# Involution kernel: the second weight product of a block placed between two gathers on TensorE

## What was changed

In a TensorE step, `weights(s, par, 1)` (the tap weights of rows 2 and 3 of block s) was issued after both gathers of block s - 1. It is now issued between the gather of row 2 and that of row 3. The instructions are the same ones, and every wait in the three functions stays as it was.

```diff
                     if before:
                         gather_last(s - 1, 1 - par, 2)
                         gather(s - 1, 1 - par, 2)
+                    weights(s, par, 1)
+                    if before:
                         gather_last(s - 1, 1 - par, 3)
                         gather(s - 1, 1 - par, 3)
-                    weights(s, par, 1)
                     if nxt2:
                         y_of(s + 2, par)
                     if nxt:
```

## The computation

```python
def _L0_conv_ref(x, w1, b1, wd, bd, w2, b2):     # B, C, H, W = 8, 256, 128, 128; K = 3; G = 16; GC = 16
    y = jnp.einsum('oc,bchw->bohw', w1, x) + b1[None, :, None, None]           # 256 -> 64 channels
    y = jax.lax.conv_general_dilated(y, wd, ..., feature_group_count=CR) + bd  # 3x3 depthwise
    w = jnp.einsum('oc,bchw->bohw', w2, y) + b2[None, :, None, None]           # 64 -> 9 taps x 16 groups
    w = w.reshape(B, G, K, K, H, W)
    ...
    for kh in range(K):
        for kw in range(K):
            out = out + xp[:, :, :, kh:kh + H, kw:kw + W] * w[:, :, kh, kw][:, :, None, :, :]
    return out.reshape(B, C, H, W)
...
x = x + _L0_conv_ref(_gn(x), ...)      # group norm, involution, residual
x = x + _L1_conv_ref(_gn(x), ...)      # group norm, linear attention, residual
```

## Where the time went without the edit

| | before |
|---|---|
| time, median of 3 (lowest to highest) | 6508.54 us (6506.11 to 6511.02) |
| time of the profiled execution | 6509.88 us |
| span in its profile | 6507.7 us |
| mean granted clock of TensorE | 0.987 |
| TensorE matmuls busy | 6107.0 us, 94% |
| VectorE busy | 5453.0 us, 84% |
| ScalarE busy | 4662.0 us, 72% |
| GpSimd busy | 3236.8 us, 50% |

### Its profile

One profiled execution on the slowest core, in us unless ns is written; L12 is line 12 of the kernel. 1 busy time (PEld: TensorE's weight loads), 2 busy tenths in 40 slices (PEclk: granted clock), 3 DMA queues, 4 the chain that ended last, 5 costly groups with the idle time before them and its releaser, 6 DMA issues.

```text
span 6507.7 us, 145677 instructions
## 1 busy us (share of the span) xinstructions
PE 6107.0 (94%) x42804; PEld 5085.2 (78%) x42804; DVE 5453.0 (84%) x8356; ACT 4662.0 (72%) x9729; POOL 3236.8 (50%) x2564
## 2 busy tenths in 40 slices
PE   4999999999999999999999999899999999999999
PEld 3878778787787877878778786787877878778786
DVE  7998789887898868988689886898878988789875
ACT  3766877668776687766877669676696766967668
POOL 3970359603686036950369504794047930479304
PEclk9999999999999999999999999999999999999999
DMA  3002630027300272002720128101280012800125
GB/s 113 0 13 74 212 127 0 19 74 226 108 0 24 74 241 88 0 29 73 253 71 0 33 81 261 52 0 38 78 279 33 0 43 88 280 17 0 47 86 181
DMA packets 494902, 555.72 MB, mean 85 GB/s; under 512 B 26004, under 2 KB 291608, under 8 KB 494744
## 3 DMA queue, kind: packets, MB, share of 16 engines
q1 hardware_dynamic: 489032, 542.74, 26.2%
q10 hardware_dynamic: 5712, 11.01, 0.5%
HBM read 273.94 MB, written 268.70 MB: 83 GB/s over the span
## 4 chain that ended last, share of the span: by engine, by line
PE 67%; POOL 13%; DVE 10%; issue 5%; ACT 1%; DVEq 1%; DMA 1%; POOLq 1%; ACTq 0%; SPq 0%
PE ps L1160 14%; POOL place L393 11%; PE ps L1142 10%; PE ps L1182 10%; PE ps L1219 7%; DVE arena L782 7%; PE ps L1071 6%; PE ps L1043 6%; PE ps L1230 3%; PE ps L1150 3%; PE ps L1063 3%; POOL place L397 2%; PE ps L1022 2%; PE ps L1031 2%; DVE arena L802 1%
## 5 line engine op out<-in xcount | busy, mean ns | idle before, releaser
L782 DVE TENSOR_TENSOR arena<-ps,arena 128x512 f32<-128x512 f32 (+2 forms) x2304 | 2399.9, 1096 | 237.5 <-PE ps L1063 235.4
L393 POOL TENSOR_TENSOR place<-arena 128x768 f32<-128x768 f32 x1024 | 1868.8, 1825 | 400.7 <-DVE arena L782 380.3
L417 POOL TENSOR_TENSOR arena<-arena 128x512 f32<-128x512 f32 x512 | 641.3, 1274 | 2711.8 <-ACT arena L588 2711.8
L1160 PE MATMUL ps<-arena 128*128 128x257 f32 x4096 | 1008.8, 389 | 14.4 <-DVE arena L867 14.4
L1071 PE MATMUL ps<-turns,place 128*128 128x128 f32 x6144 | 861.9, 277 | 162.2 <-POOL place L397 152.4
L1071 PEld LDWEIGHTS ps<-turns,place 128*128 128x128 f32 x6144 | 693.5, 141 | 232.9 <-POOL place L397 232.9
L1160 PEld LDWEIGHTS ps<-arena 128*128 128x128 f32 x4096 | 735.0, 189 | 124.8 <-DVE arena L867 20.3
L397 POOL TENSOR_TENSOR place<-place,arena 128x256 f32<-128x256 f32 x1024 | 748.6, 731 | 147.1
L1142 PE MATMUL ps<-wk_parts,arena 128*128 128x256 f16 x6144 | 754.9, 273 | 3.1 <-DVE arena L852 3.1
L506 ACT ACTIVATE arena<-arena 128x512 f32<-128x512 f32 x512 | 323.8, 632 | 574.1 <-DVE arena L860 574.1
L1142 PEld LDWEIGHTS ps<-wk_parts,arena 128*128 128x128 f16 x6144 | 599.8, 98 | 144.0 <-DVE arena L852 13.2
(11 more groups left out here) (134 smaller groups left out, 10135.7 us busy)
## 6 DMA issues: line engine op xcount, KB each, us to landing
x_store<-arena SPq DMA_DIRECT2D x512, 256.0 KB, 2.3
out_dram<-X SPq DMA_DIRECT2D x256, 512.0 KB, 3.3
X<-x_in SPq DMA_DIRECT2D x235, 512.0 KB, 4.4
arena<-x_store SPq DMA_DIRECT2D x384, 256.0 KB, 3.1
place<-x_store SPq DMA_DIRECT2D x128, 256.0 KB, 3.7
arena<-x_in ACTq DMA_DIRECT2D x21, 512.0 KB, 5.1
X<-arena SPq DMA_DIRECT2D x21, 512.0 KB, 3.6
place<-wv_in SPq DMA_DIRECT2D x8, 256.0 KB, 2.8
```

Source lines behind the costliest of these rows:

```text
L393: ins = nc.gpsimd.tensor_tensor(sums[:, r % 2, :, :], prod[:, r, 0:KW, :], prod[:, r, 2 * KW:TAPS, :], ALU.add)
L417: nc.gpsimd.tensor_tensor(q_sb[:, par, h, :], q_sb[:, par, h, :], q_act[:, par, h, :], ALU.add).then_inc(q_ready, 1)
L782: return nc.vector.tensor_tensor(taps[:, rows, kws, :].rearrange("p h k (g c) -> p h k g c", c=GC), weight[:, r % 2, rows, kws, :].unsquee ...
L1160: ins = mm(ps[:, KX_BANK + h, 0:XO], k_sb[:, par, t, h * P:(h + 1) * P], xt_sb[:, par, t, :], start=(first(u, 1) and t == 0), stop=(isinst ...
```

## On the chip

New time over old: 0.9861, so faster.

| | before | after |
|---|---|---|
| median of 4 runs each | 6509.78 us | 6419.17 us (6416.43 to 6422.65) |
| ratio, 95% interval | | 0.9861 (0.9844 to 0.9878) |
| profiled execution | 6509.88 us | 6416.43 us |
| span in its profile | 6507.7 us | 6414.2 us |
| mean granted clock of TensorE | 0.987 | 0.986 |

The change saves 90.6 us, 1.4%. The work is unchanged (busy time of matmuls 6107.0 us before, 6110.5 us after), and so is the granted clock.

A forecast was written before the change was run, and what follows sets the result against it. It took a 22.51 us loop of waits through GpSimd, TensorE and VectorE as the bound, no engine alone. Saving 0.7 us in each of 124 laps gives 87 us, so 6421 us, 1.3% faster; range 6395 to 6465 us.

The forecast's parts named there:

- The loop, and the hole that takes the work: GpSimd to TensorE to VectorE and back, 22.51 us per two steps; 0.79 us of weights move into TensorE's 0.83 us hole.
- In the other step TensorE has no such hole, so the swap only changes the order there: Step of the pair without the 0.83 us idle before the gather of row 3: claimed only a changed order there.
- The size of a lap's saving: 0.79 us of weights less about 0.1 us for a late gather: 0.7 us a lap, 87 us over 124 laps.
- The way to the other side, a late gather of row 3 that holds up ScalarE and GpSimd: Gather of row 3 0.79 us later every step, delaying ScalarE and GpSimd: 50 us lost, about 6558 us; slower 0.04.

## Review

### Why the prediction was right in its number, and where its reading was wrong

**The main cause of the outcome.** The weights of rows 2 and 3 stood right behind the gather that waits for GpSimd's last sum, in a loop of waits that goes from this late gather through TensorE to the next block's first weights, to VectorE, to GpSimd and back after two steps; one round of it is called a lap here. Put ahead of that gather, they fill a hole in which TensorE was idle (0.83 us in odd steps). The lap fell from 22.51 to 21.71 us, 0.80 us for 0.79 us of weights, and the kernel from 6509.78 to 6419.17 us.

**The loop, and the hole that takes the work: right.** The prediction saw the loop through the three engines, with 0.79 us of weights in it, and moved them into the hole. The forecast was 6421 us. That VectorE does not need those weights sooner was shown by another kernel: with the weights of rows 2 and 3 back in their old place and only the next block's first transpose (0.44 us) moved into the hole, the lap fell by 0.43 us and the time by 46 us, from 6504.95 to 6459.11 us. VectorE's wait for weights, which fell from 235.4 to 137.5 us, is a result: it is the wait for a block's first weights, and these come sooner because the lap is shorter.

**"In the other step TensorE has no such hole, so the swap only changes the order there": wrong.** This would mean that the swap in odd steps alone brings everything. It brought 14.8 us of the 90.6 (6494.66 us), the swap in even steps alone 2.4 us, which is within the uncertainty. The hole is not a property of the odd step. There are two such loops side by side, one through the late gathers of odd steps and one through those of even steps, and the slower one sets the pace; the chain of waits before showed only that one (lap 22.51 us). A sign of the other stood in the timeline before: in even steps, too, the weight loads of the late gather waited for GpSimd (0.32 us), and VectorE waited 0.35 us for the first weights behind it. The other was, as far as the next kernel tells, just 0.06 us shorter: with the odd steps relieved, the lap was 22.45 us and TensorE's hole of 0.92 us had moved into the even step. The change gains 0.80 us a lap only because it shortens both. The forecast counted one saving for every lap, and the edit happened to be made in every step; that the number held in spite of this reading was luck. A kernel with 0.79 us taken from the odd loop and 0.44 us from the even one ran at 22.00 us a lap and 6450.53 us, as the lesser saving allows.

**The size of a lap's saving: a little low.** The prediction took off 0.1 us for a gather that starts late. The weights did not delay it: its weight loads still wait 0.36 us for GpSimd in the odd steps of the changed kernel, and the lap saved 0.80 us, not 0.7. Over 124 laps that is 99 us, where the forecast had 87. The span fell by 93.5 us, so a few us came back elsewhere, which was not traced; these two small misses cancelled in part.

**The way to the other side, a late gather of row 3 that holds up ScalarE and GpSimd: did not happen.** In the changed kernel ScalarE waits for gathers as often as before (280 times, 245.0 us in total after 236.8). The wait does appear when more is put ahead of that gather. With both the weights and y (the product for the block two steps ahead) there, ScalarE waited 504 times, 356.7 us in total; its copy of y came later, TensorE's depthwise product waited for that (54.6 us in total, 7.5 us before), and the kernel took 6455.19 us, 36 us more than with the change.

The Trainium skill's page "Perfetto Trace Analysis", section "Optimization Strategy", advises to find the gaps on the engine that matters, see which semaphore ends them, and make that dependency start sooner. The traces agree as far as the gap is a true sign of a loop: 0.83 us before, no matmul idle of that size in the steady laps after. They add that the gap showed one loop of two.

### What to carry to other kernels

When the steps of a schedule are alike and a chain of waits leads from step s to step s + 2, as here, a second loop of the same kind starts one step later, and the chain shows only the slower of the two. Before pricing a change to "the step with the gap", ask how long the other is, and change both. (By the same reasoning a chain that leads n steps ahead has n such loops; only two were seen here.) Work moved into a hole must have its own inputs ready by then: y put into the same hole in place of the weights made the kernel 41 us slower than it was before (6549.96 us), because what it reads was late. The neighbour loop shows in small waits at the same two places of the other step, and it is found for certain by relieving one step alone and looking where the hole goes.

### What the runs showed of the hardware that was not expected

The matmuls of y take weights of 64 columns (128x64 loads), and the other products of a step load 128 columns. In the kernel before, the transposes follow y, and their rows stand like this:

```profile
...
1005.78 0.42 PEld L1031 LDWEIGHTS ps<-turns,xn 128*128 128x128 f32 x4 [0.39 <-issue]
1005.78 0.66 PE L1031 MATMUL ps<-turns,xn 128*128 128x128 f32 x4
...
```

The loader has been idle for 0.39 us with nothing waited for that the trace shows, and the first load starts together with its matmul; the step's other four transposes have their loads start about 0.1 us ahead (1010.94 us for a matmul at 1011.05). These idle times add up to 96.9 us over 248 times, but y's matmuls are running meanwhile. What it costs on the chain of waits is 0.15 us: four transposes take 0.59 us behind y and 0.44 us elsewhere.

This cost belongs to whatever follows y, not to a particular instruction. With y moved into the hole, it stands at the gather behind it:

```profile
...
1009.84 0.42 PEld L1071 LDWEIGHTS ps<-turns,arena 128*128 128x128 f32 x4 [0.39 <-issue]
...
```

With the transpose moved away from behind y, the gather that then follows takes 1.24 us on the chain instead of 1.09, so moving the transpose saves only its 0.44 us. Whether the 64 columns are the reason was not tested.
